# Attention with its vector engine's step in another order: rounding in one stretch, query's product ahead of the maxima, key's product behind them

## Chip, cores and metric

One core of a Trainium2 chip runs the kernel. The metric is the device time of one execution in microseconds (us). PE is the tensor engine (its weight loads are listed apart, as PEld), DVE the vector engine, ACT the scalar engine, POOL is GpSimd, SP issues DMAs.

## What is computed

A transformer-like network of two layers on x (32 sequences of 64 tokens, 256 channels): a WKV recurrence, a ternary feed-forward layer, an attention layer with a self and a cross part, and a routed feed-forward layer. The change touches the attention layer alone:

```python
q = _ln(_fp8_linear_pertensor(ln_out, wq, ...).reshape(b, s, g, hpg, d), qln_w, qln_b)
k = _ln(_fp8_linear_pertensor(ln_out, wk, ...).reshape(b, s, g, d), kln_w, kln_b)
v = _fp8_linear_pertensor(ln_out, wv, ...).reshape(b, s, g, d)
core = _gqa(q, k, v)              # softmax(q k^T / sqrt(d)) v, 16 heads, 8 groups, d = 128
...                               # the same with qx from x, and kx, vx from ctx_2048
catq = _div_clamp_fp8(concatenate([core, xout]), proj_smooth)   # divide, clamp, bf16, round to fp8
out = einsum('bsi,oi->bso', catq, wproj) * (proj_in_scale * proj_w_scale)
```

## The kernel before

The stages run one after the other: WKV, ternary feed-forward, the quantising of the attention's input, self attention (instruction names that begin with s_, about 287 to 665 us of the span), cross attention (c_, about 691 to 1091 us), routed feed-forward. Both attention stages are built by attention_stage.

A **unit** is one tile of 128 tokens (two sequences) with 2 of the 8 head groups, that is 4 query heads. 16 tiles of 4 units give 64 units a stage. Every engine runs its own loop with one step for each unit, and a step holds pieces of several units, so that the engines form a pipeline. Nothing but the written order of a step and its semaphore waits sets the order on an engine. The loop's body covers 8 steps.

What an engine does in step s, in its order before the change (a unit's number in brackets):

- **PE**: key's and value's projection (s-1), probabilities times value, "pv" (s-4, line 1438), transposes of the query (s-2, 1449), output projection, "pj" (s-5, 1461), transposes of the key (s-2, 1471), query's projection (s, 1403), transposes of the probabilities (s-3, 1485), scores (s-2, 1493). The pv matmuls also wait for the normalised query qn of unit s-2, because of the PSUM bank that they write.
- **DVE**: sums of squares (unit d; 1250, 1251), Newton step of the reciprocal root in three small instructions (d; 1266, 1269, 1272), fp8 rounding in four instructions (d-3; 1279, 1282, 1287, 1291), maxima of the scores (d-1; 1257), products of query and key with the reciprocal root, qn (1296) and kn (1301) (d), division by the smoothing factors (d-2; 1333), reciprocal of the softmax's sum (d-1; 1340). At the last unit of a tile the projected output is added to x_res (1317), in the cross stage with its statistics behind it (1321).
- **ACT**: among others four exponentials with their sums (1386) as soon as the maxima are there, and behind them in its queue the squares of the next unit's key (1356), for which DVE's sum of squares waits.
- **POOL**: the last subtraction of the rounding, "cat" (1213: two bf16 tiles in SBUF, 128x512), the scaling of the probabilities (1218), and once a tile the conversion of the next tile's input (1195; in the cross stage 1198 and 1200 too). In the self stage it also prepares weights of the cross stage (718, 720) in three of four steps.

DVE's rounding and its Newton step are called piece by piece in turn; a Newton piece reads and writes tiles of 128x6 in SBUF. In the Newton step and in the rounding each instruction waits for the one before it of its own chain:

```python
norm.mark(nc.vector.scalar_tensor_tensor(t6[:], g6[:], -0.5, g6[:], ALU.mult, ALU.mult))     # 1266
norm.mark(nc.vector.tensor_tensor(t6[:], t6[:], v6[:], ALU.mult))                            # 1269
nc.vector.scalar_tensor_tensor(r6[:], t6[:], 1.5, g6[:], ALU.add, ALU.mult)                  # 1272
```

Of the kernel before, what the change touches and what calls it, by code (L numbers as in the profile page):

```python
# [560 lines left out]
def wait_unit(eng, sem, value):  # L561
    if value is not None:
        eng.wait_ge(sem, value)
# [508 lines left out]
def attention_stage(k, kind, xq8, aw, work, chunks, ctxT):  # L1072
# [18 lines left out]
    with ExitStack() as own:  # L1091
# [6 lines left out]
        def sg(nm):  # L1098
            return sem(f"{name}_{nm}")
# [38 lines left out]
        q_done, kv_done, tq_done, t_done = sg("q_done"), sg("kv_done"), sg("tq_done"), sg("t_done")  # L1138
# [11 lines left out]
        def units(i, o, *backs):  # L1150
            return [Unit(i, o, WIDTH, ROUNDS, b) for b in backs]
# [5 lines left out]
        def q_bank(u):  # L1157
            return q_ps[u.o % 2]

        def kv_bank(u):  # L1160
            return kv_ps[u.o % 2]
# [6 lines left out]
        with nc.Block() as block:  # L1168
# [65 lines left out]
            def _(dve):  # L1234
# [8 lines left out]
                def step(i, o):  # L1243
                    u, sm, pv, f8, pj = units(i, o, 0, 1, 2, 3, 4)

                    def norm_guess():
                        norm.at(u.count(3))
                        dve.wait_ge(sqq_ready, u.count(1, 1))
                        dve.wait_ge(sqk_ready, u.count(1, 1))
                        norm(nc.vector.tensor_reduce(v6[:], sq[:].rearrange("p (h d) -> p h d", d=D), AX.X, ALU.add))  # L1250
                        nc.vector.tensor_scalar(v6[:], v6[:], 1.0 / D, LN_EPS, ALU.mult, ALU.add
                                                ).then_inc(var_ready, 1)
# [9 lines left out]
                    def newton(part):  # L1262
                        if part == 0:
                            dve.wait_ge(rs_ready, u.count(1, 1))
                            dve.wait_ge(var_ready, u.count(1, 1))
                            norm.mark(nc.vector.scalar_tensor_tensor(t6[:], g6[:], -0.5, g6[:], ALU.mult, ALU.mult))
                        elif part == 1:
                            norm.settle()
                            norm.mark(nc.vector.tensor_tensor(t6[:], t6[:], v6[:], ALU.mult))
                        else:  # L1270
                            norm.settle()
                            nc.vector.scalar_tensor_tensor(r6[:], t6[:], 1.5, g6[:], ALU.add, ALU.mult
                                                           ).then_inc(r_ready, 1)

                    def round8(part):
                        if part == 0:
                            catc.at(f8.count(3))
                            dve.wait_ge(y_ready, f8.count(1, 1))
                            catc.mark(nc.vector.tensor_scalar(yb[:], yb[:], FP8_MAX, -FP8_MAX, ALU.min, ALU.max))
                        elif part == 1:  # L1280
                            catc.settle()
                            catc.mark(nc.vector.tensor_scalar(eb[:].bitcast(U16), yb[:].bitcast(U16), 0x7F80, None,
                                                              ALU.bitwise_and))
                        elif part == 2:
                            catc.settle()
                            wait_unit(dve, cat_ready, f8.before(1))
                            catc.mark(nc.vector.tensor_scalar(mb[:], eb[:], 2.0 ** -6, 1.5 * 2.0 ** 4, ALU.max,
                                                              ALU.mult))
                        elif part == 3:
                            catc.settle()  # L1290
                            nc.vector.tensor_tensor(tb[:], yb[:], mb[:], ALU.add).then_inc(cadd_ready, 1)  # L1291

                    def normalised():
                        dve.wait_ge(r_ready, u.count(1, 1))
                        wait_unit(dve, t_done, u.before(1))
                        nc.vector.tensor_tensor(qn[:].rearrange("p (h d) -> p h d", d=D),  # L1296
                                                q_bank(u).rearrange("p (h d) -> p h d", d=D),
                                                r6[:, 0:HU].unsqueeze(2).broadcast_to([P, HU, D]), ALU.mult
                                                ).then_inc(qn_ready, 1)
                        dve.wait_ge(v_ready, u.count(1, 1))  # L1300
                        nc.vector.tensor_tensor(kn[:].rearrange("p (h d) -> p h d", d=D),
                                                kv_bank(u)[:, 0:KW].rearrange("p (h d) -> p h d", d=D),
                                                r6[:, HU:HU + GU].unsqueeze(2).broadcast_to([P, GU, D]), ALU.mult
                                                ).then_inc(kn_ready, 1)

                    if u.live:
                        norm_guess()
                    for part in range(3):
                        if f8.live:
                            round8(part)  # L1310
                        if u.live:
                            newton(part)
                    if pj.live and pj.o % UT == UT - 1:

                        dve.wait_ge(pj_done, pj.count(1, 1))
# [3 lines left out]
                        if not own_kv:  # L1319
                            dve.wait_ge(x_added, tile_of(i, o, 4) + 1)  # L1320
                            nc.vector.bn_stats(k["stat6"][:, bass.ds(tile_of(i, o, 4), 1), :].rearrange(
                                "p a c -> p (a c)"), xt)
                    if f8.live:
                        round8(3)
                    if sm.live:
                        maxima()
                    if u.live:
                        normalised()
                    if pv.live:
                        dve.wait_ge(pv_done, pv.count(1, 1))  # L1330
                        wait_unit(dve, cadd_ready, pv.before(1))
# [5 lines left out]
                    if sm.live:  # L1337
                        dve.wait_ge(exp_ready, sm.count(4, 4))
                        wait_unit(dve, pn_ready, sm.before(1))
                        nc.vector.reciprocal(rsum[:], psum_s[:]).then_inc(rsum_ready, 1)  # L1340

                pipeline(dve, step, ROUNDS, WIDTH, 4)

            @block.scalar
# [566 lines left out]
```

## Time and profile before

| | |
|---|---|
| median of 3 runs | 1179.42 us (1179.37 to 1182.78) |
| profiled execution, its own time | 1184.29 us |
| its span, first to last instruction | 1182.6 us |
| mean granted clock of PE, share of full speed | 0.881 |
| busy share of the span | PE 76%, PEld 67%, DVE 77%, ACT 62%, POOL 33% |
| busy, self stage from 340 to 640 us | PE 282.34, DVE 243.44, ACT 240.76, POOL 122.92 us |
| busy, cross stage from 740 to 1060 us | PE 310.52, DVE 252.91, ACT 230.35, POOL 113.77 us |

The span is what the trace covers. A busy share over the whole span mixes stages with different limits, so the attention stages are read by stretches of their own. A wait in brackets behind a timeline's row, as [0.66 <-ACT s_g L1371], is the idle time of the engine just before that instruction and what ended it.

### The profile page before, as it was taken

The page shows a single profiled execution, that of the slowest core. Times are in us where ns is not written, and L with a number is a line of the kernel's source. Part 1 is how long each engine was busy: PE and PEld are TensorE (multiplying, and loading weights), DVE is VectorE, ACT ScalarE, POOL GpSimd, SP SyncE. Part 2 cuts the span into 40 slices and gives each one's busy share as a digit, 9 for nine tenths or more (in the row PEclk, how much of TensorE's full clock was granted, in tenths as well). Part 3 has the DMA queues.
Part 4 walks back from the last instruction along what each step waited for, and adds up shares of the span by engine and source line. Part 5 has one row for each costly group of instructions (what it writes and reads, how often), then busy time and mean ns, then how long its engine had stood idle before and what let it go on. Part 6 is the DMA issues. An engine that isn't in the chain of part 4 may idle for free. (4 is left out here: it accounts for less than half of the span.)

```text
span 1182.6 us, 23732 instructions
## 1 busy us (share of the span) xinstructions
PE 897.4 (76%) x6878; PEld 793.9 (67%) x6878; DVE 909.8 (77%) x2442; ACT 727.6 (62%) x2471; POOL 391.3 (33%) x498
## 2 busy tenths in 40 slices
PE   3720066423999999999998469999999999997638
PEld 2610033213888888888888458888888888887627
DVE  7989989887888888888888447777777777776471
ACT  3454044374878878877887357777777777774313
POOL 0009900000334444444443443343333433333124
PEclk9865589756999999999999569999999999998559
DMA  6022100002000000000000120000000000000400
GB/s 217 1 108 71 36 1 0 0 0 107 2 2 0 0 0 0 0 0 0 0 0 1 46 79 6 6 6 9 4 4 4 9 4 4 0 0 1 147 19 18
DMA packets 18265, 26.95 MB, mean 23 GB/s; under 512 B 1264, under 2 KB 15408, under 8 KB 17456
## 3 DMA queue, kind: packets, MB, share of 16 engines
q1 hardware_dynamic: 17840, 25.41, 6.3%
q0 software_dynamic: 384, 1.05, 0.3%
q8 instruction: 19, 0.31, 0.1%
q14 instruction: 22, 0.18, 0.0%
HBM read 23.83 MB, written 2.62 MB: 22 GB/s over the span
## 5 line engine op out<-in xcount | busy, mean ns | idle before, releaser
L1213 POOL TENSOR_TENSOR c_cat<-c_tb,c_mb 128x512 fp32r<-128x512 bf16 x64 | 74.3, 1161 | 143.8 <-DVE c_tb L1291 143.8
L1213 POOL TENSOR_TENSOR s_cat<-s_tb,s_mb 128x512 fp32r<-128x512 bf16 x64 | 74.1, 1158 | 112.8 <-DVE s_tb L1291 112.8
L1386 ACT ACTIVATE c_p<-c_kT_sc_ps,c_nmax 128x64 f32<-128x64 f32 x256 | 76.7, 312 | 53.5 <-DVE c_nmax L1257 53.5
L1403 PE MATMUL s_qo_ps<-wq,s_xqf 128*128 128x512 f32 x256 | 76.0, 419 | 32.5 <-POOL s_xqf L1195 32.5
L1386 ACT ACTIVATE s_p<-s_kT_sc_ps,s_nmax 128x64 f32<-128x64 f32 x256 | 76.7, 312 | 26.8 <-DVE s_nmax L1257 23.8
L1403 PE MATMUL c_qo_ps<-wq,c_xqf 128*128 128x512 f32 x256 | 77.0, 423 | 17.2 <-DVE wv L645 17.1
L1461 PE MATMUL s_pj_ps<-wp,s_cat 128*128 128x256 f32 x512 | 79.6, 300 | 1.5 <-POOL s_cat L1213 1.5
L1461 PE MATMUL c_pj_ps<-wp,c_cat 128*128 128x256 f32 x512 | 79.0, 298 | 1.5 <-POOL c_cat L1213 1.5
L1218 POOL TENSOR_TENSOR c_pn<-c_p,c_rsum 128x256 f32<-128x256 f32 x64 | 39.2, 613 | 115.0 <-DVE c_rsum L1340 115.0
L1218 POOL TENSOR_TENSOR s_pn<-s_p,s_rsum 128x256 f32<-128x256 f32 x64 | 39.2, 613 | 112.0 <-DVE s_rsum L1340 112.0
L1333 DVE TENSOR_TENSOR c_yb<-c_qo_ps,c_ism 128x512 bf16<-128x512 f32 x64 | 44.3, 692 | 37.8 <-PE c_qo_ps L1438 37.8
L1403 PEld LDWEIGHTS s_qo_ps<-wq,s_xqf 128*128 128x128 f32 x256 | 44.2, 193 | 38.7 <-POOL s_xqf L1195 32.9
L1333 DVE TENSOR_TENSOR s_yb<-s_qo_ps,s_ism 128x512 bf16<-128x512 f32 x64 | 44.2, 691 | 33.7 <-PE s_qo_ps L1438 33.7
L1461 PEld LDWEIGHTS s_pj_ps<-wp,s_cat 128*128 128x128 f32 x512 | 67.7, 197 | 2.2 <-POOL s_cat L1213 1.8
L1461 PEld LDWEIGHTS c_pj_ps<-wp,c_cat 128*128 128x128 f32 x512 | 67.3, 195 | 2.1 <-POOL c_cat L1213 2.0
L1493 PE MATMUL s_kT_sc_ps<-s_kT,s_qT 128*128 128x64 f32 x512 | 65.4, 271 | 1.2 <-ACT s_kT L1364 1.1
L1493 PE MATMUL c_kT_sc_ps<-c_kT,c_qT 128*128 128x64 f32 x512 | 65.2, 271 | 0.9 <-ACT c_kT L1364 0.9
L1250 DVE TENSOR_REDUCE c_v<-c_sq 128x6 f32<-128x768 f32 x64 | 59.3, 927 | 7.5 <-ACT c_sq L1356 7.5
L1493 PEld LDWEIGHTS s_kT_sc_ps<-s_kT,s_qT 128*128 128x128 f32 x512 | 63.0, 194 | 2.4 <-issue 1.7
L1493 PEld LDWEIGHTS c_kT_sc_ps<-c_kT,c_qT 128*128 128x128 f32 x512 | 63.1, 194 | 1.6 <-issue 1.4
L1438 PE MATMUL s_qo_ps<-s_pT,s_v 64*128 64x128 f32 x512 | 46.8, 302 | 22.8 <-DVE s_qn L1296 22.2
L1250 DVE TENSOR_REDUCE s_v<-s_sq 128x6 f32<-128x768 f32 x64 | 59.3, 926 | 4.5 <-ACT s_sq L1356 4.5
(359 smaller groups left out, 2899.4 us busy)
## 6 DMA issues: line engine op xcount, KB each, us to landing
x_res<-in_x SPq DMA_DIRECT2D x4, 512.0 KB, 6.0
vT<-in_ctxT SPq DMA_DIRECT2D x2, 1024.0 KB, 10.8
tf_work<-in_wqT SPq DMA_DIRECT2D x2, 1024.0 KB, 5.9
tf_work<-in_wprojT SPq DMA_DIRECT2D x2, 1024.0 KB, 5.5
w_work<-in_wqxT SPq DMA_DIRECT2D x2, 1024.0 KB, 6.5
w_work<-in_wkvxT SPq DMA_DIRECT2D x2, 1024.0 KB, 8.2
c_ctx<-in_ctxT SPq DMA_DIRECT2D x16, 128.0 KB, 2.2
w_work<-in_wprojT SPq DMA_DIRECT2D x2, 1024.0 KB, 7.3
```

What stands on the lines that cost most here:

```text
L1213: nc.gpsimd.tensor_tensor(cat[out8.o % 2][:], tb[:], mb[:], ALU.subtract).then_inc(cat_ready, 1)
L1218: nc.gpsimd.tensor_tensor(pn[:].rearrange("p (a t) -> p a t", a=4), pe_s[:].rearrange("p (a t) -> p a t", a=4), rsum[:].unsqueeze(2).broad ...
L1250: norm(nc.vector.tensor_reduce(v6[:], sq[:].rearrange("p (h d) -> p h d", d=D), AX.X, ALU.add))
L1333: nc.vector.tensor_tensor(yb[:].rearrange("p (h b s) -> p h b s", h=HU, b=2), out_banks(pv).rearrange("p b (h s) -> p h b s", h=HU), ism[: ...
L1386: nc.scalar.activation(pe_s[:, a * S:(a + 1) * S], sc_ps[:, a * S:(a + 1) * S], ACT.Exp, bias=nmax[:, a:a + 1], accum_out=psum_s[:, a:a + ...
L1403: last = nc.tensor.matmul(out_ap, x_col(h), w_pair[part][:, h, c0:c1], start=(n == 0), stop=(n == 2 * KC - 1))
L1438: last = nc.tensor.matmul(out_banks(pv)[:, b, g * P:(g + 1) * P], v_s[pv.o % 4][rows, g * D:(g + 1) * D], pT[rows, g * P:(g + 1) * P], sta ...
L1461: last = nc.tensor.matmul(pj_ps[:, 0:C], cat[pj.o % 2][:, a * P:(a + 1) * P], wp[part][:, gpj * HU + a, :], start=(gpj == 0 and a == 0 and ...
L1493: last = nc.tensor.matmul(sc_ps[:, a * S:(a + 1) * S], qT[:, a * P:(a + 1) * P], kT[:, g * P + b * S:g * P + (b + 1) * S], start=True, sto ...
```

## The change

In every step of both attention stages DVE's instructions are the same in kind, number and size; their order changes. The four rounding instructions come without Newton pieces between them. The addition to x_res, where there is one, follows the whole rounding. The three Newton instructions come behind both. The query's product comes directly behind them, ahead of the maxima, and the key's product behind the maxima. The query's product waits for the transposes of the last query alone (tq_done), the key's product for those of the key (t_done); before, the query's product waited for t_done. No other engine's code changes.

```diff
--- before.py
+++ after.py
@@ -1290,14 +1290,17 @@
                             catc.settle()
                             nc.vector.tensor_tensor(tb[:], yb[:], mb[:], ALU.add).then_inc(cadd_ready, 1)
 
-                    def normalised():
+                    def normalised_query():
                         dve.wait_ge(r_ready, u.count(1, 1))
-                        wait_unit(dve, t_done, u.before(1))
+                        wait_unit(dve, tq_done, u.before(1))
                         nc.vector.tensor_tensor(qn[:].rearrange("p (h d) -> p h d", d=D),
                                                 q_bank(u).rearrange("p (h d) -> p h d", d=D),
                                                 r6[:, 0:HU].unsqueeze(2).broadcast_to([P, HU, D]), ALU.mult
                                                 ).then_inc(qn_ready, 1)
+
+                    def normalised_key():
                         dve.wait_ge(v_ready, u.count(1, 1))
+                        wait_unit(dve, t_done, u.before(1))
                         nc.vector.tensor_tensor(kn[:].rearrange("p (h d) -> p h d", d=D),
                                                 kv_bank(u)[:, 0:KW].rearrange("p (h d) -> p h d", d=D),
                                                 r6[:, HU:HU + GU].unsqueeze(2).broadcast_to([P, GU, D]), ALU.mult
@@ -1305,11 +1308,9 @@
 
                     if u.live:
                         norm_guess()
-                    for part in range(3):
-                        if f8.live:
+                    if f8.live:
+                        for part in range(4):
                             round8(part)
-                        if u.live:
-                            newton(part)
                     if pj.live and pj.o % UT == UT - 1:
 
                         dve.wait_ge(pj_done, pj.count(1, 1))
@@ -1320,12 +1321,14 @@
                             dve.wait_ge(x_added, tile_of(i, o, 4) + 1)
                             nc.vector.bn_stats(k["stat6"][:, bass.ds(tile_of(i, o, 4), 1), :].rearrange(
                                 "p a c -> p (a c)"), xt)
-                    if f8.live:
-                        round8(3)
+                    if u.live:
+                        for part in range(3):
+                            newton(part)
+                        normalised_query()
                     if sm.live:
                         maxima()
                     if u.live:
-                        normalised()
+                        normalised_key()
                     if pv.live:
                         dve.wait_ge(pv_done, pv.count(1, 1))
                         wait_unit(dve, cadd_ready, pv.before(1))
```

DVE's rows below stand in a plain step of the cross stage. The names are tiles: c_v the sums of squares, c_g and c_t and c_r the guess, the intermediate and the reciprocal root, c_yb to c_tb the rounding, c_nmax the maxima, c_qn and c_kn the products. Brackets hold the semaphores waited for. Before:

```order
L1250 TENSOR_REDUCE c_v<-c_sq 128x6 [waits c_sqk_ready,c_sqq_ready]
L1251 TENSOR_SCALAR c_v<-c_v 128x6 [waits c_norm_steps]
L1279 TENSOR_SCALAR c_yb<-c_yb 128x512 [waits c_y_ready]
L1266 SCALAR_TENSOR_TENSOR c_t<-c_g 128x6 [waits c_var_ready,c_rs_ready]
L1282 TENSOR_SCALAR c_eb<-c_yb 128x512 [waits c_cat_steps]
L1269 TENSOR_TENSOR c_t<-c_t,c_v 128x6 [waits c_norm_steps]
L1287 TENSOR_SCALAR c_mb<-c_eb 128x512 [waits c_cat_ready,c_cat_steps]
L1272 SCALAR_TENSOR_TENSOR c_r<-c_t,c_g 128x6 [waits c_norm_steps]
L1291 TENSOR_TENSOR c_tb<-c_yb,c_mb 128x512 [waits c_cat_steps]
L1257 TENSOR_REDUCE c_nmax<-c_kT_sc_ps 128x4 [waits c_exp_ready,c_sc_done]
L1296 TENSOR_TENSOR c_qn<-c_qo_ps,c_r 128x512 [waits c_t_done,c_r_ready]
L1301 TENSOR_TENSOR c_kn<-c_kv_ps,c_r 128x256 [waits c_v_ready]
```

After (line numbers behind the diff are 3 higher):

```order
L1250 TENSOR_REDUCE c_v<-c_sq 128x6 [waits c_sqk_ready,c_sqq_ready]
L1251 TENSOR_SCALAR c_v<-c_v 128x6 [waits c_norm_steps]
L1279 TENSOR_SCALAR c_yb<-c_yb 128x512 [waits c_y_ready]
L1282 TENSOR_SCALAR c_eb<-c_yb 128x512 [waits c_cat_steps]
L1287 TENSOR_SCALAR c_mb<-c_eb 128x512 [waits c_cat_ready,c_cat_steps]
L1291 TENSOR_TENSOR c_tb<-c_yb,c_mb 128x512 [waits c_cat_steps]
L1266 SCALAR_TENSOR_TENSOR c_t<-c_g 128x6 [waits c_var_ready,c_rs_ready]
L1269 TENSOR_TENSOR c_t<-c_t,c_v 128x6 [waits c_norm_steps]
L1272 SCALAR_TENSOR_TENSOR c_r<-c_t,c_g 128x6 [waits c_norm_steps]
L1296 TENSOR_TENSOR c_qn<-c_qo_ps,c_r 128x512 [waits c_tq_done,c_r_ready]
L1257 TENSOR_REDUCE c_nmax<-c_kT_sc_ps 128x4 [waits c_exp_ready,c_sc_done]
L1304 TENSOR_TENSOR c_kn<-c_kv_ps,c_r 128x256 [waits c_t_done,c_v_ready]
```

The Newton rows L1266, L1269 and L1272 have moved behind L1291, whose result POOL waits for, and L1257 has moved from ahead of both products to between them.

At a tile's last unit in the cross stage, DVE from the rounding on, before:

```order
L1279 TENSOR_SCALAR c_yb<-c_yb 128x512 [waits c_y_ready]
L1266 SCALAR_TENSOR_TENSOR c_t<-c_g 128x6 [waits c_var_ready,c_rs_ready]
L1282 TENSOR_SCALAR c_eb<-c_yb 128x512 [waits c_cat_steps]
L1269 TENSOR_TENSOR c_t<-c_t,c_v 128x6 [waits c_norm_steps]
L1287 TENSOR_SCALAR c_mb<-c_eb 128x512 [waits c_cat_ready,c_cat_steps]
L1272 SCALAR_TENSOR_TENSOR c_r<-c_t,c_g 128x6 [waits c_norm_steps]
L1317 SCALAR_TENSOR_TENSOR x_res<-c_pj_ps,c_pscale,x_res 128x256 [waits c_pj_done]
L1321 BN_STATS stat<-x_res 128x6 [waits c_x_added]
L1291 TENSOR_TENSOR c_tb<-c_yb,c_mb 128x512 [waits c_cat_steps]
L1257 TENSOR_REDUCE c_nmax<-c_kT_sc_ps 128x4 [waits c_exp_ready,c_sc_done]
L1296 TENSOR_TENSOR c_qn<-c_qo_ps,c_r 128x512 [waits c_t_done,c_r_ready]
```

After:

```order
L1279 TENSOR_SCALAR c_yb<-c_yb 128x512 [waits c_y_ready]
L1282 TENSOR_SCALAR c_eb<-c_yb 128x512 [waits c_cat_steps]
L1287 TENSOR_SCALAR c_mb<-c_eb 128x512 [waits c_cat_ready,c_cat_steps]
L1291 TENSOR_TENSOR c_tb<-c_yb,c_mb 128x512 [waits c_cat_steps]
L1318 SCALAR_TENSOR_TENSOR x_res<-c_pj_ps,c_pscale,x_res 128x256 [waits c_pj_done]
L1322 BN_STATS stat<-x_res 128x6 [waits c_x_added]
L1266 SCALAR_TENSOR_TENSOR c_t<-c_g 128x6 [waits c_var_ready,c_rs_ready]
L1269 TENSOR_TENSOR c_t<-c_t,c_v 128x6 [waits c_norm_steps]
L1272 SCALAR_TENSOR_TENSOR c_r<-c_t,c_g 128x6 [waits c_norm_steps]
L1296 TENSOR_TENSOR c_qn<-c_qo_ps,c_r 128x512 [waits c_tq_done,c_r_ready]
L1257 TENSOR_REDUCE c_nmax<-c_kT_sc_ps 128x4 [waits c_exp_ready,c_sc_done]
L1304 TENSOR_TENSOR c_kn<-c_kv_ps,c_r 128x256 [waits c_t_done,c_v_ready]
```

The rounding's last row L1291 was behind the addition and the statistics and is now ahead of them, and the Newton rows are behind all of these.

## Rows read from the trace of the kernel before

**Rows 1.** Windows, self and cross stage; last columns: granted clock, DMA share, GB/s

```profile
340.00:640.00 300.00, 282.34 (x2286) 254.41 (x2284) 243.44 (x741) 240.76 (x909) 122.92 (x194) 1.00 0.00 0
740.00:1060.00 320.00, 310.52 (x2542) 284.13 (x2539) 252.91 (x767) 230.35 (x845) 113.77 (x145) 1.00 0.02 5
```

**Rows 2.** Line 1296: min/median/max ns, first and last start in us

```profile
L1296 DVE TENSOR_TENSOR s_qn<-s_qo_ps,s_r x64: 677/680/691, 289.0 to 650.3; 128x512 f32<-128x512 f32 x64
L1296 DVE TENSOR_TENSOR c_qn<-c_qo_ps,c_r x64: 678/680/692, 697.0 to 1077.8; 128x512 f32<-128x512 f32 x64
```

**Rows 3.** Timeline, one self unit: start us, duration us, engine, line

```profile
500.74 0.71 PE L1438 MATMUL s_qo_ps<-s_pT,s_v 64*128 64x128 f32 x8 [0.39 <-DVE s_qn L1296]
...
502.19 0.92 DVE L1250 TENSOR_REDUCE s_v<-s_sq 128x6 f32<-128x768 f32 x1
...
503.15 0.17 DVE L1251 TENSOR_SCALAR s_v<-s_v 128x6 f32<-128x6 f32 x1
503.23 0.29 DVE L1279 TENSOR_SCALAR s_yb<-s_yb 128x512 bf16<-128x512 bf16 x1
...
504.18 0.17 DVE L1266 SCALAR_TENSOR_TENSOR s_t<-s_g 128x6 f32<-128x6 f32 x1 [0.66 <-ACT s_g L1371]
504.18 1.00 PE L1493 MATMUL s_kT_sc_ps<-s_kT,s_qT 128*128 128x64 f32 x8
...
504.91 0.43 DVE L1291 TENSOR_TENSOR s_tb<-s_yb,s_mb 128x512 bf16<-128x512 bf16 x1
...
505.32 0.42 DVE L1257 TENSOR_REDUCE s_nmax<-s_kT_sc_ps 128x4 f32<-128x256 f32 x1
505.41 1.16 POOL L1213 TENSOR_TENSOR s_cat<-s_tb,s_mb 128x512 fp32r<-128x512 bf16 x1 [1.58 <-DVE s_tb L1291]
...
505.66 0.68 DVE L1296 TENSOR_TENSOR s_qn<-s_qo_ps,s_r 128x512 f32<-128x512 f32 x1
505.78 0.32 ACT L1386 ACTIVATE s_p<-s_kT_sc_ps,s_nmax 128x64 f32<-128x64 f32 x1 [0.23 <-DVE s_nmax L1257]
...
506.26 0.41 DVE L1301 TENSOR_TENSOR s_kn<-s_kv_ps,s_r 128x256 f32<-128x256 f32 x1
...
506.40 0.71 PE L1438 MATMUL s_qo_ps<-s_pT,s_v 64*128 64x128 f32 x8 [0.22 <-DVE s_qn L1296]
...
506.95 0.39 ACT L1356 ACTIVATE s_sq<-s_kv_ps 128x256 f32<-128x256 f32 x1
```

**Rows 4.** Waits view of the same two stretches: us in total, times, longest

```profile
PE s_qo_ps L1438 <- DVE s_qn L1296: 17.7, 52, 0.6
...
PE c_qo_ps L1438 <- DVE c_qn L1296: 8.8, 14, 0.7
```

**Rows 5.** Timeline of DVE, end of the cross stage, rounding alone

```profile
1089.50 0.29 DVE L1279 TENSOR_SCALAR c_yb<-c_yb 128x512 bf16<-128x512 bf16 x1
...
1090.48 0.42 DVE L1291 TENSOR_TENSOR c_tb<-c_yb,c_mb 128x512 bf16<-128x512 bf16 x1
```

**Rows 6.** Timeline of the cross stage, and line 1266 over all units

```profile
845.77 0.72 POOL L1200 TENSOR_TENSOR c_ctxp<-c_ctx,c_ctxp 128x256 fp32r<-128x256 f32 x1
...
845.92 0.60 DVE L1266 SCALAR_TENSOR_TENSOR c_t<-c_g 128x6 f32<-128x6 f32 x1 [0.48 <-ACT c_g L1371]
...
L1266 DVE SCALAR_TENSOR_TENSOR c_t<-c_g x64: 165/166/606, 696.0 to 1075.5; 128x6 f32<-128x6 f32 x64
```

**Rows 7.** Timeline of the self stage beside GpSimd's conversion of a tile

```profile
496.28 0.17 DVE L1340 RECIPROCAL s_rsum<-s_psums 128x4 f32<-128x4 f32 x1
...
497.32 0.77 DVE L1251 TENSOR_SCALAR s_v<-s_v 128x6 f32<-128x6 f32 x1
...
497.23 0.82 POOL L1195 CAST s_xqf<-xq 128x768 fp32r x1
```

**Rows 8.** Timeline, the addition to x_res in the cross stage

```profile
1076.14 0.48 DVE L1317 SCALAR_TENSOR_TENSOR x_res<-c_pj_ps,c_pscale,x_res 128x256 f32 x1
```

**Rows 9.** Windows view behind a gap of PE, end of the cross stage

```profile
1079.00:1082.00 3.00, 3.00 (x19) 2.84 (x17) 2.32 (x6) 0.96 (x3) 0.74 (x2) 0.52 0.00 0
```

## Prediction

> **What bounds the kernel now.** First the windows view of the two stretches in the middle of the attention stages [rows 1]: PE is busy 282 of 300 us and 311 of 320 us, at full granted clock (1.00), DVE 81% and 79%, POOL about a third. PE looks like the bound. Then the spacing of one instruction that occurs once a unit, the query's product [rows 2]: 63 intervals in 650.3 - 289.0 = 361.3 us and in 1077.8 - 697.0 = 380.8 us, so a unit takes 5.735 us (self) and 6.044 us (cross). Then the waits [rows 4]: PE waits for the query's product 17.7 us in 52 units of the self stretch (0.34 a unit) and 8.8 us in the cross stretch, whose 320 us hold 53 units (0.17). PE is nearly, not quite, the bound.
>
> The timeline [rows 3] shows which ring closes a unit. PE's pv starts at 500.74; its scores end 504.18 + 1.00 = 505.18; the maxima start at 505.32, the query's product at 505.66; it ends at 506.34 and the next pv starts at 506.40. That is 5.66 us, and the maxima lie inside it. The Newton step is in a second ring of about that length: its first piece waited 0.66 us for ACT's guess at 504.18, while the rounding stood in the gaps.
>
> **What the change does to this ring.** The query's product no longer stands behind the maxima, so PE's wait can go. If this were all, the gain would be at most 61 x (0.34 + 0.17) = 31 us: 61 units a stage, since in the first three there is no rounding. But the maxima and the exponentials are now behind everything, and so another ring has to be added up.
>
> **The ring through the exponentials.** I count from the start of the first exponential, E = 0 (505.78 in rows 3).
> - The next unit's squares follow the four exponentials on ACT at 506.95 - 505.78 = 1.17 and take 0.39: 1.56. DVE's sum of squares waits for them. A release between engines takes 0.04 (maxima end at 505.74, exponential at 505.78): 1.60.
> - Sum of squares to its scaling 503.15 - 502.19 = 0.96, scaling to the first rounding piece 0.08: 2.64.
> - Rounding in one stretch: the end of the cross stage shows it with nothing between, 1089.50 to 1090.48 + 0.42 [rows 5], 1.40: the last piece, tb, ends at 4.04.
> - Newton, without contention: an instruction that waits for nothing starts 0.08 before the end of the one ahead (503.15 + 0.17 against 503.23), one that waits for it 0.04 behind its end. With 0.17 for each of the three: starts at 3.96, 4.17 and 4.38. Query's product at 4.59, maxima 0.60 later (as the key's product stands 0.60 behind the query's, 505.66 and 506.26), exponential 0.46 behind the maxima's start: 5.65.
>
> So even without contention this ring is as long as the old one; the mask that the guess's 0.66 us gave to the rounding is used up, since the guess, ready at 504.18 or 1.99 behind the sum of squares, now finds DVE in the rounding until 2.44 behind it.
>
> **The wait that comes in.** The end of tb releases POOL's cat: 504.91 + 0.43 = 505.34, cat at 505.41, for 1.16 us [rows 3]. Before, maxima and products stood beside cat; all read PSUM, and the query's product keeps 677 to 692 ns in 128 cases [rows 2]. Now the Newton pieces stand there, and they read SBUF only. In the trace, where the first Newton piece starts while POOL runs a subtraction of two SBUF tiles (1200, 845.77 + 0.72 = 846.49), it takes 0.60 instead of 0.17 and ends at 846.52, 0.03 behind POOL's end; this line's longest case is 606 ns, its median 166 [rows 6]. The scaling of the squares does the same beside the conversion 1195: 497.32 + 0.77 = 498.09 against 497.23 + 0.82 = 498.05 [rows 7]. DVE is not slowed, it is held until POOL ends.
>
> The Trainium skill (SBUF — State Buffer, Who interferes with whom) states this as a rule: a DVE instruction with two SBUF inputs contends with a GpSimd instruction that reads SBUF, and whoever starts first holds the shared port for the whole instruction. All three Newton pieces have two SBUF inputs, and cat reads two SBUF tiles, so by this rule the unit takes the sum below, and by the plain durations of rows 3 alone it would take the 5.65 above. The rows of 1200 agree with the rule; for cat itself no row shows it.
>
> Worked out from the rows: cat would start at 4.04 + 0.07 = 4.11, but the first piece runs until 4.13, so I take 4.13 to 5.29. The second piece (4.17) is held and ends at 5.32. Third 5.36 to 5.53, query's product 5.57, maxima 6.17, exponential **6.63**. If instead the second piece slips in ahead of cat and delays it, the third ends no earlier; the sum is the same. Lower bound: cat is not delayed (4.11 to 5.27) and only the third piece is held, ending at 5.30: product 5.34, exponential 6.40. PE isn't in this ring: pv starts 0.06 behind the product's end, at 6.25 + 0.06 = 6.31, for the unit before at -0.32, and its scores end 505.18 - 500.74 = 4.44 behind that, at 4.12, 2 us ahead of the maxima. With 5.735 - 0.34 = 5.40 us of work a self unit, PE will idle a good 1 us in each.
>
> **Units that differ.** At a tile's last unit the addition (0.48 [rows 8]) lies between tb and the Newton step, beside cat, and reads PSUM. All three pieces come into cat's hold: first ends 5.32, then two more, product 5.78, exponential 6.82 to 6.84. I take 6.83; the statistics of the cross stage fit ahead of 5.29 too. At the unit with a conversion the scaling is held: the conversion begins 497.23 - 496.28 = 0.95 behind the softmax's reciprocal, which now starts about 1.33 (just behind the four exponentials; an estimate from the 1.17), so at 2.28 to 3.10, and the scaling wants 2.56. It ends at 3.13 instead of 2.73, all behind it 0.4 late: 7.03. Before, 0.66 of idle time hid this. In the cross stage three shorter POOL instructions stand there and can hold rounding pieces; between 0.1 and 0.8, I take 0.5: 7.13.
>
> **Sum.** Self (6.63 x 2 + 6.83 + 7.03)/4 = 6.78, less 5.735 = 1.045, x 61 = 64 us. Cross (6.63 x 2 + 6.83 + 7.13)/4 = 6.81, less 6.044 = 0.76, x 61 = 47 us. Together 111 us on the profiled execution's own 1184.3 us: 1295. The median of the runs is 5 us lower: **1290 us**. Lower end: 6.40 in all units, 6.60 at a tile's last, 61 x (6.45 - 5.735) = 44 and 61 x (6.45 - 6.044) = 25: 1248. Upper end: holds of rounding pieces by POOL's weight preparation too, 0.2 a unit, 61 x 2 x 0.2 = 24 more, and some 0.1 a unit of releases, 12: 1325. This case has a chance of **0.80**.
>
> **Rivals.**
> - *No hold* (0.10). Cat reads bf16 tiles; the trace has no small SBUF instruction beside cat, only beside 1200 and 1195. Then the ring is 5.65, a tile's last unit 0.4 to 1.0 longer, as today. What PE's wait gives back the late exponentials take: 1180 us, 1170 to 1190. It decides if the second Newton piece takes 0.16 beside cat.
> - *PE becomes the bound* (0.04), the case that is faster: the hold is absent and the exponentials' ring has slack that I don't see, for instance since ACT gets to the squares earlier. PE's wait is gone: 1179 - 31 = 1148. It needs a ring of at most 5.735 - 0.34 = 5.40 us in the self stage, 0.25 under my sum. Against it: each of its pieces is a row.
> - *PE's clock falls* (0.06). Behind a gap, at 1079 to 1082 us, the granted clock is 0.52, the lower level of 1.2 GHz [rows 9]; in both stretches with PE 94% and 97% busy it is 1.00 [rows 1]. With PE idle 15 to 20% of each unit it could fall in part of them. PE's work in a self unit is 5.40 us at full speed and up to twice that at half, so a fifth of the units at half clock costs some 25 x (10.8 - 6.8) = 100 us more: about 1390. Against it: PE would still be busy 80% of each unit, and today's waits of up to 0.6 and 0.7 us [rows 4] leave the clock at 1.00.
>
> Measurement tells 0.3% (3.5 us) from no change. Faster: 0.04 and a small part of the no-hold case, 0.05. Same: 0.06 of it. Slower: the rest, 0.89. The range of 8 in 10 is the first case with its bounds, 1245 to 1325.
>
> **What the profile after would show.** The query's product spaced about 6.7 us in both stages; the second Newton piece (1269) about 1.1 us instead of 0.16, ending just behind cat, and the first one instead at a tile's last unit; PE waiting about 1 us a unit for the query's product; ACT waiting longer for the maxima; rounding without idle time between its pieces. Wrong I would be if 1269 and 1272 kept 0.16 us, if cat began only behind all three pieces, or if the granted clock in the middle of a stage were below 1.00.

## Result, and the profile after

The changed kernel takes 1304.45 us (median of 4 runs, 1302.42 to 1308.51) against 1180.26 us for the kernel before on the same chip: a ratio of 1.105, 95% interval 1.102 to 1.109. The forecast was 1290 us in a range of 1245 to 1325. The profiled execution took 1302.42 us.

The page of the changed kernel, its span and the busy time of each engine:

```profile
span 1300.7 us, 23858 instructions
...
PE 904.6 (70%) x6878; PEld 796.5 (61%) x6878; DVE 1079.6 (83%) x2442; ACT 701.5 (54%) x2471; POOL 390.2 (30%) x498
```

PE's busy time is about what it was (904.6 against 897.4 us), and with the same 2442 instructions DVE is busy 1079.6 instead of 909.8 us. DVE's busy share rose from 77% to 83% without any work added: an instruction that is held counts as busy, and the three Newton lines alone grew from 67.8 to 166.3 us. That is 98.5 of the 169.8 us; another 14 us are other lines. The rest is not time held: by the timelines, neighbouring instructions of DVE overlap some 57 us less than before.

The lines of the query's product and of the three Newton pieces (min/median/max in ns, first and last start in us), which answer to [rows 2] and [rows 6]:

```profile
L1296 DVE TENSOR_TENSOR s_qn<-s_qo_ps,s_r x64: 691/691/693, 288.6 to 720.3; 128x512 f32<-128x512 f32 x64
L1296 DVE TENSOR_TENSOR c_qn<-c_qo_ps,c_r x64: 691/691/693, 765.0 to 1196.2; 128x512 f32<-128x512 f32 x64
...
L1266 DVE SCALAR_TENSOR_TENSOR s_t<-s_g x64: 157/159/1028, 288.0 to 719.0; 128x6 f32<-128x6 f32 x64
L1266 DVE SCALAR_TENSOR_TENSOR c_t<-c_g x64: 156/159/494, 764.0 to 1195.4; 128x6 f32<-128x6 f32 x64
...
L1269 DVE TENSOR_TENSOR s_t<-s_t,s_v x64: 166/1147/1156, 288.2 to 719.9; 128x6 f32<-128x6 f32 x64
L1269 DVE TENSOR_TENSOR c_t<-c_t,c_v x64: 166/1151/1161, 764.2 to 1195.8; 128x6 f32<-128x6 f32 x64
...
L1272 DVE SCALAR_TENSOR_TENSOR s_r<-s_t,s_g x64: 166/166/1055, 288.4 to 720.1; 128x6 f32<-128x6 f32 x64
L1272 DVE SCALAR_TENSOR_TENSOR c_r<-c_t,c_g x64: 165/166/1037, 764.4 to 1196.0; 128x6 f32<-128x6 f32 x64
```

A unit now takes (720.3 - 288.6)/63 = 6.852 us in the self stage and (1196.2 - 765.0)/63 = 6.844 us in the cross stage. Times 63 intervals these are 70.4 and 50.4 us more than before, together 120.8; the spans differ by 1300.7 - 1182.6 = 118.1. Hence all of the loss is in the two stages' units. The second piece, 1269, has a median of 1147 and 1151 ns. The other two have a median of 159 to 166 ns; three of their four maxima are about 1 us, that of 1266 in the cross stage is 494 ns.

The whole timeline shows more than these medians. In each of the 122 units with a rounding, exactly one of the three pieces takes more than 0.3 us: the first in 31 units, the second in 69, the third in 22. Whichever it is, it ends 0.01 to 0.03 us behind cat's end.

One unit of the self stage, from the query's product to the next (start us, duration us), beside [rows 3]:

```profile
526.23 0.69 DVE L1296 TENSOR_TENSOR s_qn<-s_qo_ps,s_r 128x512 f32<-128x512 f32 x1
526.84 0.41 DVE L1257 TENSOR_REDUCE s_nmax<-s_kT_sc_ps 128x4 f32<-128x256 f32 x1
...
526.98 0.71 PE L1441 MATMUL s_qo_ps<-s_pT,s_v 64*128 64x128 f32 x8 [1.61 <-DVE s_qn L1296]
...
527.29 0.31 ACT L1389 ACTIVATE s_p<-s_kT_sc_ps,s_nmax 128x64 f32<-128x64 f32 x1 [2.89 <-DVE s_nmax L1257]
...
528.46 0.40 ACT L1359 ACTIVATE s_sq<-s_kv_ps 128x256 f32<-128x256 f32 x1
528.61 0.18 DVE L1343 RECIPROCAL s_rsum<-s_psums 128x4 f32<-128x4 f32 x1 [0.18 <-ACT s_p L1389]
...
528.95 0.95 DVE L1250 TENSOR_REDUCE s_v<-s_sq 128x6 f32<-128x768 f32 x1 [0.17 <-ACT s_sq L1359]
...
529.95 0.42 POOL L720 TENSOR_TENSOR w_work<-w_work,w_sums  x1 [0.17 <-POOL w_sums L718]
...
530.02 0.50 DVE L1279 TENSOR_SCALAR s_yb<-s_yb 128x512 bf16<-128x512 bf16 x1
...
531.21 0.43 DVE L1291 TENSOR_TENSOR s_tb<-s_yb,s_mb 128x512 bf16<-128x512 bf16 x1
...
531.55 0.16 DVE L1266 SCALAR_TENSOR_TENSOR s_t<-s_g 128x6 f32<-128x6 f32 x1
531.72 1.16 POOL L1213 TENSOR_TENSOR s_cat<-s_tb,s_mb 128x512 fp32r<-128x512 bf16 x1 [1.35 <-DVE s_tb L1291]
...
531.75 1.15 DVE L1269 TENSOR_TENSOR s_t<-s_t,s_v 128x6 f32<-128x6 f32 x1
...
532.93 0.17 DVE L1272 SCALAR_TENSOR_TENSOR s_r<-s_t,s_g 128x6 f32<-128x6 f32 x1
533.13 0.69 DVE L1296 TENSOR_TENSOR s_qn<-s_qo_ps,s_r 128x512 f32<-128x512 f32 x1
```

Start at 531.21: tb ends at 531.64, cat starts at 531.72 and ends at 532.88. The second piece starts 0.03 behind cat, and ends at 532.90, 0.02 behind cat's end. Only then come the third piece and the query's product. PE has waited 1.61 us for that product and ACT 2.89 us for the maxima. DVE in turn waits twice for ACT: at 528.61 for the exponentials' sums and at 528.95 for the squares. That is the ring through the exponentials; the unit is 533.13 - 526.23 = 6.90 us.

The last unit of a tile, where the addition to x_res lies between tb and the Newton step:

```profile
552.02 0.43 DVE L1291 TENSOR_TENSOR s_tb<-s_yb,s_mb 128x512 bf16<-128x512 bf16 x1
552.37 0.48 DVE L1318 SCALAR_TENSOR_TENSOR x_res<-s_pj_ps,s_pscale,x_res 128x256 f32 x1
552.76 0.95 DVE L1266 SCALAR_TENSOR_TENSOR s_t<-s_g 128x6 f32<-128x6 f32 x1
553.74 0.17 DVE L1269 TENSOR_TENSOR s_t<-s_t,s_v 128x6 f32<-128x6 f32 x1
```

Here the first piece meets cat and takes 0.95 us, the second 0.17. The waits of the two engines behind DVE (us in total, times, longest), in 300 us of the self and 320 us of the cross stage, beside [rows 4]:

```profile
ACT s_p L1389 <- DVE s_nmax L1257: 100.7, 43, 2.9
PE s_qo_ps L1441 <- DVE s_qn L1296: 59.9, 42, 1.7
...
PE c_qo_ps L1441 <- DVE c_qn L1296: 45.3, 46, 1.4
```

PE's wait for the query's product, the one that the changed order could take away, has grown from 17.7 us in 52 cases to 59.9 in 42, 1.4 us each, in the self stretch, and from 8.8 us in 14 cases to 45.3 in 46 in the cross stretch.

The windows view of both stretches and of 20 us of the first (last columns: granted clock, DMA share, GB/s):

```profile
340.00:640.00 300.00, 240.14 (x1895) 216.17 (x1894) 266.40 (x614) 190.00 (x754) 102.73 (x161) 0.98 0.00 0
540.00:560.00 20.00, 15.98 (x117) 14.46 (x118) 17.23 (x42) 12.07 (x48) 6.16 (x12) 0.91 0.00 0
840.00:1160.00 320.00, 274.66 (x2217) 249.13 (x2216) 282.34 (x671) 191.94 (x741) 98.84 (x129) 1.00 0.02 4
```

### The profile page after: what moved, and what is told of

The parts are those of the page before. It is cut to its first block and busy times, and to the rows that moved or that the text cites. A ratio compares the mean times of both kernels' runs of the same rounds, so it can differ in the third digit from the quotient of the medians.

```text
span 1300.7 us, 23858 instructions
## 1 busy us (share of the span) xinstructions
PE 904.6 (70%) x6878; PEld 796.5 (61%) x6878; DVE 1079.6 (83%) x2442; ACT 701.5 (54%) x2471; POOL 390.2 (30%) x498
## 5 line engine op out<-in xcount | busy, mean ns | idle before, releaser
L1441 PEld LDWEIGHTS s_qo_ps<-s_pT,s_v 64*128 64x128 f32 x512 | 34.6, 190 | 96.8 <-DVE s_qn L1296 73.8
L1441 PE MATMUL c_qo_ps<-c_pT,c_v 64*128 64x128 f32 x512 | 46.3, 299 | 60.7 <-DVE c_qn L1296 60.2
L1441 PEld LDWEIGHTS c_qo_ps<-c_pT,c_v 64*128 64x128 f32 x512 | 34.3, 188 | 73.0 <-DVE c_qn L1296 56.5
```

The lines of the kernel that those rows point to most:

```text
L1441: last = nc.tensor.matmul(out_banks(pv)[:, b, g * P:(g + 1) * P], v_s[pv.o % 4][rows, g * D:(g + 1) * D], pT[rows, g * P:(g + 1) * P], sta ...
```

## Experiments

Each was made on the changed kernel or on the one before. The times are medians, the ratios are to the kernel before on the same chip. The kernels' line numbers differ from each other by a few. A **hold** below is the wait of a DVE instruction beside a running GpSimd instruction, until that one ends. A further kernel, e11, gave no result; it stands with e10.

| | kernel | us | ratio (95% interval) |
|---|---|---|---|
| e1 | products' order alone | 1168.0 | 0.987 (0.985 to 0.989) |
| e2 | rounding and Newton step in stretches alone | 1273.2 | 1.076 (1.074 to 1.078) |
| e3 | changed kernel, Newton step ahead of tb | 1173.9 | 0.994 (0.992 to 0.995) |
| e4 | changed kernel, cat waits for the Newton step | 1201.8 | 1.017 (1.016 to 1.019) |
| e5 | e3, addition behind the key's product | 1159.0 | 0.981 (0.979 to 0.983) |
| e6 | e1, addition behind the key's product | 1155.3 | 0.977 (0.975 to 0.980) |
| e8 | changed kernel, key's squares ahead of the exponentials | 1288.1 | 1.090 (1.087 to 1.092) |
| e9 | e6 with e8's move | 1154.9 | 0.978 (0.975 to 0.981) |
| e10 | changed kernel, one Newton tile in PSUM | 1220.9 | 1.034 (1.030 to 1.037) |

**e4: the hold taken away, DVE's order kept.** One wait more on POOL:

```diff
                         pool.wait_ge(cadd_ready, out8.count(1, 1))
+                        if u.live:
+                            pool.wait_ge(r_ready, u.count(1, 1))
                         wait_unit(pool, pj_done, out8.before(2))
```

> DVE's order exactly as in the changed kernel; POOL's cat waits in addition for the last Newton piece of the same step, so it starts some 0.5 us later and beside the products, which read PSUM. Hold theory: Newton pieces keep 0.17 us, the ring is 5.65 us in a plain unit, longer at a tile's last and at those with weight preparation or conversion: 1200 us, 1185 to 1220. Rival (the order of DVE itself costs the time): no better than the changed kernel, 1295 to 1315 us.

It took 1201.8 us. DVE and, in the last row, POOL in its profile:

```profile
537.27 0.43 DVE L1293 TENSOR_TENSOR s_tb<-s_yb,s_mb 128x512 bf16<-128x512 bf16 x1
537.61 0.16 DVE L1268 SCALAR_TENSOR_TENSOR s_t<-s_g 128x6 f32<-128x6 f32 x1
537.80 0.17 DVE L1271 TENSOR_TENSOR s_t<-s_t,s_v 128x6 f32<-128x6 f32 x1
538.00 0.17 DVE L1274 SCALAR_TENSOR_TENSOR s_r<-s_t,s_g 128x6 f32<-128x6 f32 x1
538.20 0.69 DVE L1298 TENSOR_TENSOR s_qn<-s_qo_ps,s_r 128x512 f32<-128x512 f32 x1
...
538.25 1.15 POOL L1215 TENSOR_TENSOR s_cat<-s_tb,s_mb 128x512 fp32r<-128x512 bf16 x1 [1.82 <-DVE s_r L1274]
```

The three pieces take 0.16 to 0.17 us, and cat stands beside the query's product, which reads PSUM. An added wait made the kernel 103 us faster: 1.105 against 1.017 is 0.088, or 104 us of the 124 lost. The rival, that DVE's order costs the time by itself, falls to the other 20 us.

Where these lie, the spacing of the query's product tells: 5.963 us in the self stage against 5.734 before, 6.107 against 6.044 in the cross stage, 14 and 4 us over 63 intervals. Around 500 us, a tile's last unit takes 6.32 us instead of 5.93, a plain one 5.92 to 5.99 instead of 5.65 to 5.75, a conversion's 6.03 or 6.04 instead of 5.83 to 5.88. No Newton piece starts beside cat in any unit of e4.

**e10: the hold taken away without moving anything.** Only where the tile t lies is changed:

```diff
-        v6, r6, t6, l6 = (sb(nm, [P, HU + GU]) for nm in ("v6", "r6", "t6", "l6"))
+        v6, r6, l6 = (sb(nm, [P, HU + GU]) for nm in ("v6", "r6", "l6"))
...
         pj_ps = psum("pj_ps", [P, 512])
+        t6 = pj_ps[:, C:C + HU + GU]
```

> The changed kernel with every instruction in its place; only the 128x6 tile t, between the Newton pieces, lies in the unused part of the output projection's PSUM bank. The second and third Newton piece then have one SBUF input each, the first still two. If the hold comes from two SBUF inputs beside a reading cat: in plain units 1269 falls from 1.16 us to under 0.25 us and the unit loses about 0.95 us; at a tile's last unit, where the first piece stands beside cat, 1266 stays at 0.4 to 0.95 us. 1304 - 0.95 x 92 = 1217 us, 1203 to 1235. Rival (any DVE instruction that touches SBUF, or that writes it, is held beside cat): 1269 or 1272 stays near 1.1 us, 1296 to 1312 us.

It took 1220.9 us. The Newton pieces of the self stage in its profile (min/median/max ns), and a plain unit in which two of them stand beside cat:

```profile
L1267 DVE SCALAR_TENSOR_TENSOR s_pj_ps<-s_g x64: 165/167/1171, 288.1 to 679.8; 128x6 f32<-128x6 f32 x64
...
L1270 DVE TENSOR_TENSOR s_pj_ps<-s_pj_ps,s_v x64: 172/172/173, 288.3 to 680.8; 128x6 f32<-128x6 f32 x64
...
L1273 DVE SCALAR_TENSOR_TENSOR s_r<-s_pj_ps,s_g x64: 164/165/167, 288.5 to 681.0; 128x6 f32<-128x6 f32 x64
...
522.29 1.17 POOL L1214 TENSOR_TENSOR s_cat<-s_tb,s_mb 128x512 fp32r<-128x512 bf16 x1 [1.35 <-DVE s_tb L1292]
522.32 0.17 DVE L1270 TENSOR_TENSOR s_pj_ps<-s_pj_ps,s_v 128x6 f32<-128x6 f32 x1
522.53 0.17 DVE L1273 SCALAR_TENSOR_TENSOR s_r<-s_pj_ps,s_g 128x6 f32<-128x6 f32 x1
```

The second and third piece, each with one input in SBUF and one in PSUM, never exceed 173 and 167 ns (173 and 168 in the cross stage), though in both stages together 67 of the second and 89 of the third pieces start beside cat. The first, with both inputs in SBUF, still reaches 1171 ns; at a tile's last unit at 528.45 us it takes 0.95. So for these pieces it is the second SBUF input that matters, not that a DVE instruction beside cat touches SBUF: both the third piece (into SBUF) and the second (into PSUM) went free. That an instruction with one SBUF input is always free doesn't follow: line 1251 in [rows 7] and the rounding piece at 530.02 have a single input, in SBUF, and are held by other GpSimd instructions.

The 19 us between e10 and e4 are mostly the first piece's hold: a tile's last unit takes 7.11 us against 6.32 in e4 (self) and 6.91 against 6.68 (cross), 16 times each, together 16 us. In e11 the guess was to lie in PSUM as well, to free the first piece too. It could not be built, because this piece multiplies the guess by itself and would have taken both of its inputs from PSUM. So a kernel in this order with all three pieces free was not measured.

**e3: the Newton step ahead of tb.**

```diff
                     if f8.live:
-                        for part in range(4):
+                        for part in range(3):
                             round8(part)
+                    if u.live:
+                        for part in range(3):
+                            newton(part)
...
+                    if f8.live:
+                        round8(3)
                     if u.live:
-                        for part in range(3):
-                            newton(part)
                         normalised_query()
```

> As the changed kernel, but the three Newton pieces stand ahead of the last rounding piece, tb, whose end releases cat; products in the changed order. Hold theory: nothing small is beside cat, all Newton pieces keep 0.17 us, ring 5.6 us and PE close to the bound: 1175 us, 1160 to 1195. Rival (a Newton chain in one piece is too long, whatever runs beside it; its releases of 0.04 us and the lost mask are the cost): 1270 to 1305 us.

It took 1173.9 us, as the hold theory expected. The same Newton chain in one piece, 0.4 us ahead of its place, is no longer held: no Newton piece starts beside cat. The kernel to compare with is e1 below, which differs from e3 only in that rounding and Newton pieces take turns. It took 1168.0 us, so the chain in one piece costs 6 us by itself. Behind tb, in the changed kernel, the same chain costs some 136 us (1304 against 1168).

**e1 and e2: each half of the change alone.** In e1 rounding and Newton pieces take turns as before, and the products stand in the new order. In e2 it is the other way round.

```diff
 e1                                          e2
 for part in range(3):                       for part in range(4):
     round8(part)                                round8(part)
     newton(part)                            ...   # addition to x_res
 ...   # addition to x_res                   for part in range(3):
 round8(3)                                       newton(part)
 normalised_query()                          maxima()
 maxima()                                    normalised_query()
 normalised_key()                            normalised_key()
```

> The Newton step stays between the rounding pieces as before; only the order of the products changes (query's product, maxima, key's product). Hold theory (the loss comes from the Newton pieces that stand beside POOL's cat): no small SBUF instruction stands beside cat, so lines 1266, 1269 and 1272 keep 0.16 to 0.17 us in a plain unit. The ring through the exponentials is about 5.8 us, PE's wait for the query's product nearly vanishes, and both cancel: 1190 us, 1175 to 1205. Rival (the loss comes from the exponentials being 0.6 us later, behind the query's product): most of the change's 124 us is here already, above 1240 us.

> The rounding in one stretch and the Newton step behind it as in the changed kernel, but maxima, query's product, key's product in the order of before. Hold theory: the second Newton piece still takes about 1.15 us, the maxima start 0.60 us earlier than in the changed kernel in each of 122 units: 1304 - 73 = 1231 us, 1215 to 1250. Rival (late exponentials): within 1 per cent of before, 1170 to 1192 us.

Both fell on the side of the hold, and both missed in size. e1 took 1168.0 us, under the expected range. DVE in one of its units:

```profile
521.46 0.95 DVE L1250 TENSOR_REDUCE s_v<-s_sq 128x6 f32<-128x768 f32 x1 [0.16 <-ACT s_sq L1361]
...
523.13 0.17 DVE L1266 SCALAR_TENSOR_TENSOR s_t<-s_g 128x6 f32<-128x6 f32 x1
...
523.90 0.43 DVE L1291 TENSOR_TENSOR s_tb<-s_yb,s_mb 128x512 bf16<-128x512 bf16 x1
524.24 0.68 DVE L1296 TENSOR_TENSOR s_qn<-s_qo_ps,s_r 128x512 f32<-128x512 f32 x1
```

The first Newton piece starts 523.13 - 521.46 = 1.67 us behind the sum of squares. I had carried over the 1.99 us of [rows 3], at which the guess came before. With the query's product earlier, PE's transposes and ACT's work on the transposed key are earlier too: in the kernel before, that work starts at 503.25, behind a wait of 0.39 us for PE and 0.10 behind the start of 1251; here it starts at 522.15, 0.29 ahead of 1251. The guess, which follows it on ACT, starts 0.45 behind 1251 instead of 0.79. The query's product follows tb's start by 0.34, and the unit takes 5.50 us (from 518.74).

e2 took 1273.2 us, 42 above the expected. I had only shortened the ring through the exponentials by 0.6 us. Another closes this kernel:

```profile
510.36 0.68 DVE L1296 TENSOR_TENSOR s_qn<-s_qo_ps,s_r 128x512 f32<-128x512 f32 x1
510.96 0.41 DVE L1304 TENSOR_TENSOR s_kn<-s_kv_ps,s_r 128x256 f32<-128x256 f32 x1
511.85 0.69 DVE L1336 TENSOR_TENSOR s_yb<-s_qo_ps,s_ism 128x512 bf16<-128x512 f32 x1 [0.49 <-PE s_qo_ps L1441]
...
512.54 0.92 DVE L1250 TENSOR_REDUCE s_v<-s_sq 128x6 f32<-128x768 f32 x1
...
515.26 1.16 DVE L1269 TENSOR_TENSOR s_t<-s_t,s_v 128x6 f32<-128x6 f32 x1
...
516.55 0.42 DVE L1257 TENSOR_REDUCE s_nmax<-s_kT_sc_ps 128x4 f32<-128x256 f32 x1
516.89 0.68 DVE L1296 TENSOR_TENSOR s_qn<-s_qo_ps,s_r 128x512 f32<-128x512 f32 x1
```

The key's product is directly behind the query's, then DVE is idle 0.49 us until PE's pv is done (511.85), and no wait for ACT follows. The ring of this unit is DVE, PE's pv and DVE again, 516.89 - 510.36 = 6.53 us. In the changed kernel the maxima fill 0.33 us of that idle time; only 0.15 is left. So the order of the products is worth 14 us (1182 to 1168) in favour where the Newton step is not held, and costs 31 us (1273 to 1304) where it is held: there the exponentials stand behind the hold and the product both.

**e8: is it the ring through the exponentials?**

```diff
-                        act.wait_ge(kv_done, u.count(1, 1))
-                        nc.scalar.activation(sq[:, QW:QW + KW], kv_bank(u)[:, 0:KW], ACT.Square).then_inc(sqk_ready, 1)
...
                         nc.scalar.activation(sq[:, 0:QW], q_bank(q), ACT.Square).then_inc(sqq_ready, 1)
+                        act.wait_ge(kv_done, q.count(1, 1))
+                        nc.scalar.activation(sq[:, QW:QW + KW], kv_bank(q)[:, 0:KW], ACT.Square).then_inc(sqk_ready, 1)
```

> The changed kernel with one move on ACT: the squares of the key come ahead of the four exponentials instead of behind them. It tests the ring through the exponentials. If it closes the unit, the sum of squares no longer waits for ACT (0.17 us a unit idle ahead of line 1250 in the changed kernel) and can follow the softmax's reciprocal at once: about 0.26 us a unit less, 1304 - 32 = 1272 us, 1262 to 1285. Rival (DVE's own work and the hold close it, or PE does): under 8 us, 1296 to 1308 us. The hold stays in both, 1269 at about 1.15 us.

It took 1288.1 us: 16 us less, between both expected ranges. DVE behind the exponentials:

```profile
545.92 0.18 DVE L1343 RECIPROCAL s_rsum<-s_psums 128x4 f32<-128x4 f32 x1 [0.18 <-ACT s_p L1389]
546.09 0.95 DVE L1250 TENSOR_REDUCE s_v<-s_sq 128x6 f32<-128x768 f32 x1
```

The wait of 0.17 us for the squares is gone, and the sum follows the reciprocal after 0.17 instead of 0.34 us; but the reciprocal itself still waits 0.18 us for the exponentials. 0.17 us in 122 units is 21 us, near the 16 measured; I had counted 0.26 a unit, as if the reciprocal were followed at the distance of an instruction that waits for nothing. A plain unit of the cross stage went from 6.69 to 6.52 us, which is the 0.17. The ring is confirmed, with about half of the expected gain: it goes through the exponentials' sums as well as through the squares.

**e5, e6 and e9: a faster kernel.** The addition to x_res is next waited for by PE's first output projection of the following tile, so it can stand in DVE's idle time behind the key's product. In e5 and e6 its block of code moves, unchanged, behind the last call of the step's products:

```diff
-                    if pj.live and pj.o % UT == UT - 1:
-                        ...
                     if u.live:
                         normalised_key()
+                    if pj.live and pj.o % UT == UT - 1:
+                        ...
```

> The Newton step ahead of tb as in e3, and the addition to x_res (with the cross stage's statistics) behind the key's product instead of between Newton step and tb. If the ring through the exponentials closes the unit, a tile's last unit loses 0.4 us (self) and 0.9 us (cross), 16 times each: 1174 - 20 = 1154 us, 1146 to 1165. Rival (PE closes the unit, its work of 5.40 and 5.87 us): no change from e3, 1168 to 1178 us.

> The interleaved rounding and Newton step of before with the changed order of the products (e1), and the addition behind the key's product. Same two theories: 1168 - 18 = 1150 us, 1142 to 1160, or 1163 to 1172 us.

> e6 with the squares of the key ahead of the exponentials as in e8. If the ring through the exponentials still closes units in e6, another 8 us or so until PE is the bound: 1142 us, 1130 to 1152. If PE already is, the same as e6.

e5 took 1159.0 us and e6 1155.3, 15 and 13 us less than e3 and e1 and both in the range of the ring, which speaks against PE as the bound at a tile's last unit. e9 took 1154.9 us and gained nothing over e6, as expected for the case that PE is the bound already. e6 beats both kernels, 1155.3 us or 2.3% under the kernel before. Its units take 5.55 and 5.83 us by the spacing of the query's product, and PE is busy 292.7 of 300 us of the self stage (340 to 640) and 300.0 of 300 us of the cross stage (740 to 1040), at a granted clock of 1.00. In e9 PE waits for that product 8.0 us in 300 of the self stage. So little is left without less work on PE, though a busy PE isn't at its peak: the 5.83 us are already under the 5.87 that I had taken for PE's work in the cross stage (spacing before less the waits of [rows 4]), so that figure was no floor.

## Why the prediction was right, step by step

- **The wait that comes in** was right in place, size and form: about 1.15 us on 1269 in 69 of 122 units, 0.95 us on 1266 at a tile's last in the self stage (0.38 in the cross stage, where the statistics stand ahead of it), ends 0.01 to 0.03 us behind cat. The alternative, that the second piece slips in ahead of cat and the third is held, occurs in 22 units, with up to 1037 and 1055 ns on 1272. I had given it the same sum; these units are 0.11 us shorter (6.90 instead of 7.01 at a conversion of the self stage, 7.21 instead of 7.32 in the cross stage). e4 and e10 show by two means that the hold is 84 to 104 us of the 124; e10 leaves the hold of the first piece.
- **The ring through the exponentials** was right. A plain cross unit was put at 6.63 us; the spacings between 870 and 1155 us (forecast in brackets) are 6.69 or 6.70 in the plain unit behind a conversion, 6.80 to 6.82 and once 6.94 in the one behind a tile's last, 6.89 or 6.90 at a tile's last (6.83) and 7.21 to 7.33 at a conversion (7.13). In the self stage a conversion's unit is 6.90 or 7.01 (7.03), but a plain one 6.90 (6.63) and a tile's last 7.10 (6.83).
- **The term that was undersized** is in these self units, plain and last. The hold of a rounding piece by POOL's weight preparation stood in the sum at nothing and only in the upper end of the range, at 0.2 us. It is there: line 720 starts at 529.95, the first rounding piece at 530.02 takes 0.50 instead of 0.29. 30 of the stage's 64 first rounding pieces take 0.50, so this is 30 x 0.21 = 6 us. Before, 10 did: mostly the piece had started ahead of line 720, and the idle time behind it hid the rest. The 6 us are most of the 7 by which the profiled executions' difference, 118.1 us, is above the forecast 111. The other 7 of the 14 us between 1290 and the median aren't a term of the kernel: the forecast set the median 5 us under the profiled execution, as before, but the changed kernel's median is 2 us above its own (1304.45 against 1302.42).
- **Where no gain came from:** PE's wait did not go. It grew, as forecast ("about 1 us"): fourfold a unit in the self stretch, to 1.4 us, and to 1.0 us in the cross stretch. No kernel tried with tb ahead of the Newton step was faster than before.
- **PE's clock** as a rival was nearly absent: 1.00 in the cross stretch, but 0.98 in the self stretch (0.91 over 540 to 560 us), which is below the 1.00 that the prediction named as a sign against it. PE was idle 1.71 us up to 554.98; the granted clock is 0.75 from 554 to 556 us and 0.50, the lower level of 1.2 GHz, from 556 to 558. In the unit from 554.14 us on DVE waits 0.75 us for pv, and that unit takes 7.29 us instead of 6.90. Only one other self unit is as long (7.27), so this is under 1 us.
- The Trainium skill's rule (SBUF — State Buffer, Who interferes with whom) on two SBUF inputs beside a reading GpSimd instruction agrees with e10's rows, 173 ns against 1147 for the same piece beside cat.

That e4's remaining 20 us come from the addition, the conversions and the weight preparation is argued from the spacings and timelines. Only for the addition do e5 and e6 show that moving it gains time, and they show it in other orders.

## What to carry to other kernels

When instructions are moved on DVE, look at what GpSimd runs at their new place, and what releases it: here the instruction moved ahead released the very GpSimd instruction that then held the ones behind it. A small instruction can lose many times its own length, 0.16 us becoming 1.15, and in the profile this is busy time, not a wait: a line whose maximum is several times its least time is the sign. If it has two different SBUF inputs, put one in PSUM, as e10 did, or move it to where GpSimd is idle. And add up every ring that closes a unit, with the queue's order on each engine: the same reordering of the products gave 14 us in one surrounding and cost 31 in another.

## What was not expected

That an added wait on the blocking engine can be worth 103 us (e4), and that a 6-column tile in another memory is worth 84 (e10), with its instructions hardly slower for it: 172 against 166 ns for the second piece. The hold of a 512-column rounding piece in bf16, with a single input, was expected at most as the upper end of the range; new is that at the end of it the piece still needs a part of its own time: started at 530.02, it ends 0.15 us behind line 720's end at 530.37, where the 6-column pieces end 0.01 to 0.03 behind cat's.
